# A tokenizer, attention and mixture-of-experts block: row work on 128-token tiles, wider query and key fills, and a written-out order of every engine

**Profiler page.** The page is one execution under the profiler, slowest core; times in us unless marked ns, Lnnn a source line. Parts: engine busy times, 40 slices in busy tenths (PEclk is TensorE's granted clock), DMA queues, the critical chain, the costliest instruction groups (busy, mean ns, idle before and its releaser), DMA issues. The chain is left out here.

```text
span 321.8 us, 9123 instructions
## 1 busy us (share of the span) xinstructions
PE 276.8 (86%) x3221; PEld 251.4 (78%) x3221; DVE 182.0 (57%) x544; ACT 149.0 (46%) x365; POOL 171.8 (53%) x271
## 2 busy tenths in 40 slices
PE   3469999999999999899661199999999999999950
PEld 3367898998988989788541179989999999998940
DVE  1677856679797797776654034435454444454430
ACT  1504745546465555565602143453445555555410
POOL 3533416458668577667687206445444444646651
PEclk9959999999999999999955569999999999999995
DMA  7901899999999110011011416778888888887882
GB/s 251 406 29 37 302 326 360 359 348 350 322 296 333 55 30 26 13 35 34 26 33 30 126 69 191 215 222 221 235 226 234 239 233 241 234 239 207 233 243 24
DMA packets 28035, 61.43 MB, mean 191 GB/s; under 512 B 2644, under 2 KB 20588, under 8 KB 27876
## 3 DMA queue, kind: packets, MB, share of 16 engines
q1 hardware_dynamic: 22340, 55.94, 51.3%
q0 software_dynamic: 5664, 5.08, 10.3%
HBM read 37.93 MB, written 23.08 MB: 190 GB/s over the span
## 5 line engine op out<-in xcount | busy, mean ns | idle before, releaser
L551 POOL DMA_INDIRECT out<-y,to_row x32 | 56.4, 1761 | 68.8 <-issue 33.1
L1219 PE MATMUL score_ps<-w_s,hid 128*128 128x192 f32 x384 | 66.4, 328 | 0.2 <-ACT hid L719 0.2
L1219 PEld LDWEIGHTS score_ps<-w_s,hid 128*128 128x128 f32 x384 | 62.1, 190 | 0.6 <-ACT hid L719 0.5
L649 ACT CAST w_s<-stage 128x768 f16<-128x768 f32 x34 | 28.1, 830 | 53.8 <-DMA stage<-in_w 40.3
L862 DVE TENSOR_TENSOR w_s<-stage,w_s 128x1536 f16<-128x1536 f32 x17 | 29.9, 1760 | 37.0 <-ACT w_s L649 37.0
L1021 PE MATMUL fill_ps<-xt,w_s 128*128 128x256 f16 x320 | 39.6, 282 | 0.9 <-DVE xt L969 0.9
L1021 PEld LDWEIGHTS fill_ps<-xt,w_s 128*128 128x128 f16 x320 | 32.1, 101 | 6.4 <-issue 1.2
L1021 PE MATMUL fill_ps<-xn,wqkv 128*128 128x108 f16 (+1 forms) x660 | 35.7, 209 | 0.0
L719 ACT ACTIVATE hid<-fill_ps,w_s 128x256 f32<-128x256 f32 x64 | 27.0, 476 | 17.0 <-PE fill_ps L1021 17.0
L1021 PEld LDWEIGHTS fill_ps<-xn,wqkv 128*128 128x128 f16 x660 | 33.7, 98 | 0.9 <-issue 0.2
L1010 PE MATMUL tok_ps<-tokw,patch 128*108 128x192 f32 (+1 forms) x132 | 27.3, 364 | 7.0 <-DMA tokw<-in_tok_w 5.3
(11 more groups left out here) (113 smaller groups left out, 477.1 us busy)
## 6 DMA issues: line engine op xcount, KB each, us to landing
z_slots<-blank SPq DMA_DIRECT2D x5, 3344.0 KB, 15.6
stage<-in_w SPq DMA_DIRECT2D x18, 768.0 KB, 6.2
w_s<-in_w SPq DMA_DIRECT2D x18, 579.0 KB, 4.4
zg<-z_slots SPq DMA_DIRECT2D x18, 209.0 KB, 2.9
patch<-in_patches SPq DMA_DIRECT2D x10, 324.0 KB, 5.1
stage<-in_w_qkv SPq DMA_DIRECT2D x2, 768.0 KB, 8.9
b2all<-in_b SPq DMA_DIRECT2D x1, 1536.0 KB, 17.4
out<-base_row SPq DMA_DIRECT2D x10, 81.0 KB
```

What stands on the lines that cost most here:

```text
L551: pool.indirect_dma_start(out, bass.IndirectOffsetOnAxis(ap=to_row[:, buf, t:t + 1], axis=0), y[:, buf, t, :], None, compute_op=ALU.add).t ...
L649: return act.copy(w1_s[:, buf, 0, c, :], w1_stage[:, buf, c * F:(c + 1) * F])
L1219: mm = pe.matmul(score_ps[:, t, 0:D], hid[:, buf, k, t * P:(t + 1) * P], w2_s[:, buf, k * D:(k + 1) * D], start=k == 0, stop=k == FK - 1)
```

**Timings so far.**

| what | value |
|---|---|
| time, median of 3 runs (lowest, highest) | 325.04 us (323.35, 325.62) |
| the profiled execution's own time | 323.52 us |
| span of its trace | 321.8 us |
| TensorE busy (weight loads) | 276.8 us, 86% (251.4 us, 78%) |
| VectorE, ScalarE, GpSimd busy | 182.0, 149.0, 171.8 us |
| TensorE from 16 to 24 us, from 24 to 32 us: busy | 5.49, 7.22 of 8 us |
| TensorE from 152 to 160 us, from 160 to 168 us: busy | 6.05, 5.45 of 8 us |
| last attention matmuls (scores by values) | start at 158.13 us |
| last scatter issued, last slot row landed | 176.60 us, 180.21 us |
| first hidden-layer matmul of the experts | 184.65 us |
| TensorE from 192 to 320 us (experts): busy | 117.16 of 128 us |

**Reference program.**

```python
h = layernorm(patches @ W.T + b) * ln_w + ln_b          # (32, 36, 192)
q, k, v = split((layernorm(layernorm(h)) * gamma + beta) @ w_qkv.T)   # 12 heads of 64
attn = softmax(q @ k.T / 8)                             # within one image of 36 tokens
h = h + (attn @ v) @ w_out.T + b_out
z = layernorm(h)
gate = top-2 of softmax(z @ wr.T) over 16 experts
out = h + z + sum over experts of gate[e] * (gelu(z @ w1[e].T + b1[e]) @ w2[e].T + b2[e])
```

**Change tried.** Three things change together. First, the row work goes by nine tiles of 128 tokens instead of eleven groups of 108 (the attention inside an image, and the value fills, stay with the groups of three images). Second, query and key fills take a span of two groups at once (216 tokens; spans of 108, 4 x 216 and 180), one head pair per fill, and the query and key buffers grow to match. Third, the pipeline function is gone: the calls of each engine's queue stand in a written-out list, with waits of their own in the list of TensorE where a bank is shared. Beside these, the first patches and tokenizer weights come in two halves, the attention weights come and are split in eight pieces instead of four, the slots are cleared in ten parts, each behind a count of fills, the last tile's normalised row and its split move from GpSimd to VectorE and ScalarE, and the buffers of the expert loop share their memory with the attention output. The loop over the experts is not changed.

```diff
+TILES = TOKENS // P
+SPANS = ((0,), (1, 2), (3, 4), (5, 6), (7, 8), (9, 10))
+WIDE = 2 * GROUP
+PATCHES = 3
...
+UNIT = 4 * P
+VALUES = 2 * INNER // HALVES
+PIECES = [slice(k * UNIT, (k + 1) * UNIT) for k in range(PAIR_H)] + [
+    slice(PAIR_H * UNIT + k * VALUES, PAIR_H * UNIT + (k + 1) * VALUES) for k in range(HALVES)]
...
+class Span:
     def __init__(self, no):
         self.no = no
         self.par = no % 2
+        self.first, self.last = Group(SPANS[no][0]), Group(SPANS[no][-1])
+        self.tokens = slice(self.first.tokens.start, self.last.tokens.stop)
+        self.n = self.tokens.stop - self.tokens.start
+        self.tiles = self.last.tiles
...
+class Tile:
+    def __init__(self, no):
+        self.no = no
+        self.n = P
+        self.par = no % 2
         self.half = no // 2
-        self.live = 0 <= no < GROUPS
-        self.n = LAST if no == GROUPS - 1 else GROUP
-        self.images = self.n // IMAGE
+        self.tokens = slice(no * P, (no + 1) * P)
...
-        xn = sb("xn", [P, 2, 3, GROUP], F16)
-        qk = sb("qk", [P, 2, UNITS, UH, GROUP])
-        v = sb("v", [P, 2, HEADS, DH])
+        hb_all = sb("hb_all", [P, TILES, D])
+        xn = sb("xn", [P, 3, TOKENS], F16)
+        qk = sb("qk", [P, 2, PAIR_H, 2, WIDE])
+        v = sb("v", [P, 3, HEADS, DH])
...
-            load_patches(Group(0))
-            sp.dma_start(tokw[:, :, :], tok_w.rearrange("p (k n) -> p k n", k=PK)).then_inc(tokw_in, 16)
-            sp.dma_start(aff[:, :, :], affine.rearrange("(a r n) -> a r n", a=1, r=len(AFFINE))
-                         .to_broadcast([P, len(AFFINE), D])).then_inc(rows_in, 16)
+                sp.dma_start(stage[:, PIECES[piece]], w_qkv[:, PIECES[piece]]).then_inc(qkv_in[piece], 16)
+            load_first(0)
+            load_first(1)
+            load_rows(slice(0, 3), rows_in)
+            load_patches(tile[1])
             load_qkv(0)
-            load_patches(Group(1))
+            load_rows(slice(3, 6), norm_rows_in)
             load_qkv(1)
-            load_qkv(2)
-            load_qkv(3)
+            load_patches(tile[2])
+            for piece in range(2, len(PIECES)):
+                load_qkv(piece)
             sp.dma_start(wo[:, :, :], w_out.rearrange("p (k n) -> p k n", k=PK)).then_inc(wo_in, 16)
...
+            def read_pair(k, b, pair_no):
+                act.wait_ge(fill_done, k + 1)
+                if due(b.no - 1):
+                    act.wait_ge(score_done, half_of(span[b.no - 2].last, pair_no // HP) + 1)
+                act.activation(qk[:, b.par, pair_no, :, 0:b.n],
+                               fill_ps[k % 2][:, 0:2 * b.n].rearrange("p (c t) -> p c t", c=2),
+                               ACT.Copy).then_inc(fill_read, 1)
+            def read_values(k, g, u):
+                act.wait_ge(fill_done, k + 1)
+                if due(g.no - 2):
+                    act.wait_ge(av_done, half_of(group[g.no - 3], u) + 1)
+                act.activation(v[0:g.n, g.no % 3, u * PAIR_H:(u + 1) * PAIR_H, :],
+                               fill_ps[k % 2][0:g.n, 0:PAIR_H * DH].rearrange("p (c t) -> p c t", c=PAIR_H),
+                               ACT.Copy).then_inc(fill_read, 1)
...
+            def norm_late(d):
+                dve.wait_ge(rs4_ready, d.no + 1)
+                dve.wait_ge(z_turned, d.no - 1)
+                dve.wait_ge(base_ready, d.no - 1)
+                if d.no - 2 < LATE:
+                    dve.wait_ge(zs_ready, d.no - 1)
+                dve.tensor_scalar(z[:, d.par, :], h2[:, d.par, :], mv4[:, 0:1], rs4[:, :],
+                                  ALU.subtract, ALU.mult).then_inc(z_ready, 1)
+            def split_late(d):
+                dve.wait_ge(late_high, d.no - LATE + 1)
+                for low, cols in LOWS:
+                    op = dve.tensor_tensor(zs[:, d.par, low], z[:, d.par, cols], zs[:, d.par, cols], ALU.subtract)
+                op.then_inc(late_ready, 1)
...
-            def fill(b, f):
-                ps = fill_ps[(b.par + f) % 2]
-                pe.wait_ge(xn_ready, b.no + 1)
+                turn16(a.n, xs[0:a.n, :], 0, P).then_inc(xc_turned, 1)
+            def fill_pair(k, b, pair_no):
+                ps = fill_ps[k % 2]
+                pe.wait_ge(xn_ready, b.tiles)
                 if b.no == 0:
-                    pe.wait_ge(qkv_low, 2 if f < UNITS else 4)
-                if due(b.no * FILLS + (f - 1)):
-                    pe.wait_ge(fill_read, b.no * FILLS + (f - 1))
-                tokens = lambda c: xn[:, b.par, c, 0:b.n]
-                if f < UNITS:
-                    for c in range(UH):
-                        at = (c // 2) * INNER + (2 * f + c % 2) * P
-                        mm = split_products(ps[:, c * GROUP:c * GROUP + b.n], lambda low, c: wqkv[:, low, c, at:at + P],
-                                            tokens)
-                else:
-                    width = INNER // 2
-                    at = 2 * INNER + (f - UNITS) * width
-                    mm = split_products(ps[0:b.n, 0:width], lambda low, c: wqkv[:, low, c, at:at + width], tokens,
-                                        flip=True)
+                    pe.wait_ge(qkv_low, pair_no + 1)
+                if due(k - 1):
+                    pe.wait_ge(fill_read, k - 1)
+                for c in range(2):
+                    at = pair_no * UNIT + c * P
+                    mm = split_products(ps[:, c * b.n:(c + 1) * b.n],
+                                        lambda low, half: wqkv[:, low, at + half * 2 * P:at + half * 2 * P + P],
+                                        lambda c: xn[:, c, b.tokens])
                 mm.then_inc(fill_done, 1)
...
-            def project(g):
-                pe.wait_ge(ctx_t_ready, g.no * HALVES + HALVES)
-                if g.no == 0:
+            def project(d):
+                pe.wait_ge(ctx_t_ready, d.groups * HALVES)
+                if d.no == 0:
                     pe.wait_ge(wo_in, 48)
-                token_bank_free(g.no + 5, g.no, g.no - 1)
                 for k in range(PK):
-                    mm = pe.matmul(tok_ps[0:g.n, 0:D], cx_t[:, g.par, k, 0:g.n], wo[:, k, :],
-                                   start=k == 0, stop=k == PK - 1)
+                    mm = pe.matmul(tok_ps[:, 0:D], cx_t[:, k, d.tokens], wo[:, k, :], start=k == 0, stop=k == PK - 1)
                 mm.then_inc(proj_done, 1)
...
-            def iteration(at, lag):
-                a, x, b, g, p, d, _ = lag
-                if d.live:
-                    turn_z(d)
-                if a.live:
-                    embed(a)
-                if g.live:
-                    turn_prob(g, 0)
-                if b.live:
-                    fill(b, 0)
-                if p.live:
-                    project(p)
-                if b.live:
-                    fill(b, 1)
-                if g.live:
-                    turn_prob(g, 1)
-                if x.live:
-                    turn_xc(x)
-                if d.live:
-                    logits(d)
-                if b.live:
-                    fill(b, 2)
-                    scores(b, 0)
-                if g.live:
-                    attend(g, 0)
-                if b.live:
-                    fill(b, 3)
-                    scores(b, 1)
-                if g.live:
-                    attend(g, 1)
-                if d.live:
-                    ranks(d)
-                if b.live:
-                    fill(b, 4)
             pe.wait_ge(const, CONSTS + 6)
-            pipeline(iteration)
-
-
-            final = Group(GROUPS - 1)
-            pe.wait_ge(chosen_ready, GROUPS)
+            embed(tile[0])
+            pe.wait_ge(lin_ready, 1)
+            embed(tile[1])
+            pe.wait_ge(lin_ready, 2)
+            embed(tile[2])
+            turn_xc(tile[0])
+            fill_pair(0, span[0], 0)
+            fill_pair(1, span[0], 1)
+            fill_pair(2, span[0], 2)
+            fill_pair(3, span[0], 3)
+            scores(group[0], 0, 3)
+            fill_pair(4, span[0], 4)
+            fill_pair(5, span[0], 5)
+            pe.wait_ge(lin_ready, 3)
+            embed(tile[3])
+            scores(group[0], 1, 6)
...
+            attend(group[10], 0, 57)
+            pe.wait_ge(top_i_ready, 7)
+            pe.wait_ge(lexp_ready, 7)
+            project(tile[7])
+            attend(group[10], 1, 58)
+            pe.wait_ge(h2_ready, 8)
+            ranks(tile[6])
+            pe.wait_ge(rank_ready, 7)
+            project(tile[8])
+            pe.wait_ge(zt_ready, 7)
+            turn_z(tile[7])
+            pe.wait_ge(h2_ready, 9)
+            logits(tile[7])
+            pe.wait_ge(zt_ready, 8)
+            turn_z(tile[8])
+            pe.wait_ge(top_i_ready, 8)
+            pe.wait_ge(lexp_ready, 8)
+            ranks(tile[7])
+            pe.wait_ge(rank_ready, 8)
+            logits(tile[8])
+            pe.wait_ge(top_i_ready, 9)
+            pe.wait_ge(lexp_ready, 9)
+            ranks(tile[8])
+
+            final = tile[TILES - 1]
```

(283 more changed lines are left out.)

848 lines of the change are left out of this document (611 added, 237 removed).

**Outcome.** Run time went down by 5.3%.

The kernel takes 307.74 us (median of four runs, 305.87 to 308.46) against 325.15 us before: ratio 0.9465, 95% interval 0.941 to 0.9521. The profiled execution took 308.46 us with a span of 306.7 us. Medians here are over all executions; the ratios leave out an execution that is over 1.5% above the fastest of its kernel.

A forecast was written before the change was run, and what follows sets the result against it. TensorE was taken to bound the middle of attention. Savings of 9.6 + 2 + 2 + 4 + 3 = 20.6 us, less 2 us for new waits, gave 325 - 19 = 306 us, between 296 and 316.

The forecast's parts named there:

- 11.6 us on the middle: Middle of attention: 9.6 us from row matmuls, 2 from fills, 2 from transposes, router and ranks, less 2 for new waits.
- 7 us on the two ends: Both ends of attention: 4 us from earlier fills at the start, 3 us from the new order at the end.
- TensorE work taken out comes off almost whole in the middle: Middle of attention: TensorE is busy throughout, so removed work shortens the time almost fully if other engines stay ahead.
- Nine tiles save 2/11 of 52.9 us of busy time, 9.6 us: Embedding and output projection: nine tiles for eleven groups remove 2/11 of 27.3 + 25.6 us, 9.6 us.
- The wide fills save 2 us: Query and key fills: 360 matmuls, most of them wider, take 33.7 us in place of 35.7, 2 us less.
- Two tiles' transposes, router and ranks save 2 us: Transposes, router and rank matmuls in attention: their count falls from eleven to nine, 2 us allowed.
- 2 us given back for new waits: TensorE in attention: new waits on evictions and on banks shared with VectorE cost 2 us.
- 4 us at the start: Start, where TensorE idles 2.5 of 8 us at clock 0.57: smaller weight pieces let fills begin earlier, 4 us.
- 3 us at the end: End of attention: last projection goes ahead of the z it waited for, last z leaves GpSimd, 3 us.

The follow-up runs named there:

- a second set of executions: The changed kernel, unaltered, run once more as base for further kernels: 308.40 us, ratio 0.9537 to the kernel before.
- three shortened variants of the kernel before: Kernel before with one row-matmul chunk in six left out (ratio 1.0027), two narrowed to one column (1.0023), or two narrowed with spread slot clearing (0.9963).
- clearing the slots in halves: Kernel before with slot clearing spread over ten halves and two chunks of every embed and output projection narrowed to one column: 323.38 us, ratio 0.9963.

**Why the time came out as forecast, and where a step missed.**

The main cause. The kernel went from 325.15 to 307.74 us because TensorE, which sets the pace of attention, has fewer row matmuls (embeds, that is tokenizer matmuls, and output projections) to stream there, and because the written-out list removes two waits of TensorE at the ends of attention. The middle, from the first query and key fill to the last attention matmuls, is 6.1 us shorter; the first fill comes 3.8 to 5.4 us earlier; the end, from the last attention matmuls to the first expert matmul, is 4.2 us shorter. Each was undone alone in the changed kernel. With two embeds and two projections issued twice, so that there were as many as before, the kernel took 9.25 us more by medians (6.8 by the ratios to the kernel before), and its middle was 9.85 us longer, over 3 us of it from a stall and the half clock behind it. With the third embed back in its old place it took 2.8 us more (2.4), the first fill 2.5 us later. With the transposition of the second-last tile's z ahead of the last projection it took 5.0 us more (3.3), the end 3.6 us longer.

The forecast was 306 us, between 296 and 316. Its sum was right within 2 us (held against the kernel before in a second set of executions, the change was worth 15.3 us, not 17.4, against a forecast of 19). But that is in part luck: the forecast put 11.6 us on the middle, which gave 6.1, and 7 us on the two ends, which gave 9.6 and 8.1 in two traces.

- TensorE work taken out comes off almost whole in the middle: right in mechanism for the changed kernel, as all behind a doubled embed or projection came 1.91 to 1.95 us later, four times. But it is no rule for this kernel at any order. With the row matmuls of the kernel before made shorter by a sixth, or by two chunks of six narrowed to one column, the time did not move (ratios 1.0027 and 1.0023), although each embed and projection was 0.33 or 0.27 us shorter in the trace: a stall of TensorE of 2.0 to 2.8 us at 38 us, with a granted clock of 0.50 behind it in both, took most of the gain back, and a wait on GpSimd's normalised scores that grew by 0.8 to 0.9 us took another part.
- Nine tiles save 2/11 of 52.9 us of busy time, 9.6 us: mis-sized. The busy time of those groups holds stretches at half clock (the last projection took 4.05 us). In the middle of the kernel before one embed takes 1.95 us (105.48 to 107.43) and one projection 1.99 us (108.71 to 110.70). Two of each went, and those that stayed take 0.04 to 0.1 us more each: by the spacing of the matmuls 6.9 us went.
- The wide fills save 2 us: too much. By spacing the query and key fills fell by 0.5 us (31.85 to 31.34), and with the wide fills cut in two narrow runs a fill took 0.03 us more. A half-precision matmul with its weight load takes 48 ns at 108 columns (20 in 0.96 us) and 92 ns at 216 (30 in 2.77 us): per column the two widths cost nearly the same.
- Two tiles' transposes, router and ranks save 2 us: mis-sized, by spacing 0.6 us in the middle. Value fills and scores, on which the forecast put nothing, gave another 0.65 us.
- 2 us given back for new waits: nearly right in size, 2.6 us. Listed idle time rose by 1.4 us, and the transposed scores and the scores by values take 1.25 us more by spacing. The waits are not those that the forecast named, evictions and shared banks: the largest are the stall of 1.34 us and waits on GpSimd's normalised scores, 1.6 to 1.9 us in place of 0.8.
- 4 us at the start, 3 us at the end: both were low in the first pair of traces, which have 5.4 and 4.2 us (3.8 and 4.3 with the second trace of the changed kernel), and made up for a part of the miss in the middle. The start came less from the smaller weight pieces, as the forecast had it, than from the place of the third embed: 2.5 us of first fill between the two orders. In the old place a transposition ahead of that embed waited 2.64 us, and the embed then took 4.16 us, with its matmuls 0.32 us apart instead of 0.16; in the kernel before that wait is 5.19 us, the embed behind it 4.13 us at a granted clock of 0.50.

The Trainium skill's page "Perfetto Trace Analysis", section "Identifying the Most-Contended Engine", says that the busy share of the matmuls is not a good measure of how close TensorE is to its limit, and to use the share of peak arithmetic and the busy share of the weight loads instead. In the middle the matmuls' share goes from 98.2 to 97.1%, that of the weight loads from 88.5 to 84.3%, so the second does show the new slack better. Neither gives the time: weight-load idle time rose by 4.75 us, 3.6 us of it before the matmuls of scores by values, and these with the idle time before them take only 1.1 us more.

What stays open: how much nine tiles alone would have given in the old order was not tried, since the runs there shortened the matmuls and left VectorE's and GpSimd's work for eleven groups as it was; what the smaller changes gave (the move of the last z off GpSimd, the first loads in halves), since only the spread clearing was tried alone, in the kernel before, and gave nothing (ratio 1.0023); and why the stall comes where it does.

**What to carry to other kernels.**

Price work that leaves the bounding engine by its spacing in an undisturbed stretch, not by a share of its busy time (here 6.9 us against 9.6), and then ask what ran under it: waits that it covered come back, here 2.6 of 8.7 us. Look for a list in which the engine stands for a neighbour's result while it has other work: moving one embed and one projection across such a wait gave 2 to 5 us each. Before you conclude from a removed cost that gave nothing, hold the two traces against each other step by step; here the gain was there, and a stall took most of it.

**What had not been expected of the hardware.**

TensorE can stand still for 1.3 to 2.8 us inside a run of matmuls without a releaser that the profile shows. The kernel before shows no such stall of over a microsecond, the changed kernel 1.34 us at the same matmul in two traces, three shortened variants of the kernel before 2.0 to 2.8 us at the same run of scores. The page of the changed kernel lists an instruction queue whose packets hold 16 KB each:

```profile
q8 instruction: 16, 0.26, 0.4%
```

On the trace's own time axis one such packet lands 1.3 to 1.7 us before the end of each of the nine stalls of over a microsecond: at 85.56 and 87.13 us for the changed kernel's stalls, which end at 87.04 and 88.79; 90.52 for 91.95 and 87.16 for 88.43 in the two kernels with one pair exchanged; 88.91 for 90.43 with the doubled rows; 86.04 for 87.31 with the narrow fills; 38.65 for 40.25, 39.88 for 41.25 and 39.31 for 40.80 in the shortened variants. In the kernel before the packet of that place lands at 35.68 us, and there is no stall. So the likely cause is that TensorE's next instructions came late, behind data transfers. It is a coincidence in time, not an isolated cause: clearing the slots in halves left the stall at 2.55 us.

The Trainium skill's page "Runtime: NRT & Kernel Launch", section "Instruction fetch mechanics", says that an engine's sequencer fetches its instructions in blocks of 16 KiB through its own DMA queue while it runs the current ones, and that crossing a block is mostly hidden. The packets agree with the size; in the kernel before the fetch is hidden, in nine places of the other traces it seems not to be.
